# Softmax of an axial-attention block: eight biased exponentials on ScalarE with their sums, in place of one

**Profiler page.** How to read it: one execution, slowest core, us unless ns; L and a number is a source line. 1 busy time by engine, 2 the same in 40 slices (tenths; PEclk the granted TensorE clock), 3 DMA queues, 4 the chain that set the end, 5 groups by cost and what they waited for, 6 DMA issues and landing times.

```text
span 1865.4 us, 54544 instructions
## 1 busy us (share of the span) xinstructions
PE 1822.5 (98%) x18208; PEld 1657.8 (89%) x18208; DVE 1674.8 (90%) x2783; ACT 1283.1 (69%) x2508; POOL 691.2 (37%) x568
## 2 busy tenths in 40 slices
PE   7888999999999999999999999999999999999998
PEld 5677999999999999999999999999999999999877
DVE  6889999999999999999999999999999999999865
ACT  4767777777776777777777767776777777777631
POOL 1422433433333333333333333333333333333343
PEclk9999999999999999999999999999999999999999
DMA  4111112121211111111212121111111121212111
GB/s 131 41 31 41 61 51 69 49 69 49 69 44 59 54 59 59 59 59 49 69 49 69 49 67 43 62 55 59 59 59 59 49 69 49 69 46 67 38 60 50
DMA packets 54275, 107.26 MB, mean 58 GB/s; under 512 B 7632, under 2 KB 27088, under 8 KB 54224
## 3 DMA queue, kind: packets, MB, share of 16 engines
q1 hardware_dynamic: 54080, 106.56, 18.1%
q10 hardware_dynamic: 144, 0.02, 0.0%
HBM read 80.86 MB, written 25.69 MB: 57 GB/s over the span
## 4 chain that ended last, share of the span: by engine, by line
PE 92%; DVE 3%; issue 2%; DMA 1%; POOL 1%; ACT 1%; SPq 0%; DVEq 0%; ACTq 0%
PE ps_score L405 11%; PE ps_mlp L366 11%; PE ps_mlp L364 11%; PE ps_mlp L365 11%; PE ps_z L437 10%; PE ps_un L364 10%; PE ps_un L366 10%; PE ps_un L365 10%; PE ps_pt L416 6%; DVE z_lo L854 1%; DVE score L811 1%; DVE row_max L816 1%; PE ps_z L364 0%; DVE hid_hi L905 0%; ACT u L634 0%
## 5 line engine op out<-in xcount | busy, mean ns | idle before, releaser
L1032 POOL TENSOR_TENSOR xt_lo<-xt,xt_hi 128x512 fp32r<-128x512 f32 x112 | 144.1, 1287 | 439.9 <-ACT xt_hi L646 439.9
L634 ACT ACTIVATE u<-ps_un,u_bias 128x448 f32<-128x448 f32 x448 | 266.6, 634 | 27.6 <-PE ps_un L366 22.5
L854 DVE TENSOR_TENSOR z_lo<-ps_z,z_hi 128x448 fp32r<-128x448 f32 x448 | 256.9, 615 | 0.2 <-ACT z_hi L666 0.2
L364 PE MATMUL ps_un<-z_hi,o_lo 128*128 128x224 f32 x896 | 245.6, 274 | 9.6 <-DVE z_lo L854 7.9
L666 ACT ACTIVATE z_hi<-ps_z 128x448 fp32r<-128x448 f32 x448 | 220.5, 544 | 37.9 <-PE ps_z L437 33.9
L365 PE MATMUL ps_un<-z_lo,o_hi 128*128 128x224 f32 x896 | 245.9, 274 | 0.0
L366 PE MATMUL ps_un<-z_hi,o_hi 128*128 128x224 f32 x896 | 245.7, 274 | 0.0
L839 DVE TENSOR_TENSOR prob<-expd,row_rec 120x448 f32<-120x448 f32 x224 | 237.6, 1061 | 7.7
L1027 POOL TENSOR_TENSOR x_lo<-xs,x_hi 128x448 fp32r<-128x448 f32 x112 | 144.3, 1288 | 268.5 <-DVE x_hi L805 235.5
L405 PE MATMUL ps_score<-xs,u 128*56 128x56 f32 x7168 | 233.6, 218 | 0.3 <-issue 0.3
L405 PEld LDWEIGHTS ps_score<-xs,u 128*56 128x56 f32 x7168 | 204.4, 132 | 26.0 <-issue 0.7
(11 more groups left out here) (152 smaller groups left out, 4932.7 us busy)
## 6 DMA issues: line engine op xcount, KB each, us to landing
xs<-xseq SPq DMA_DIRECT2D x112, 224.0 KB, 2.7
xt<-xtok SPq DMA_DIRECT2D x224, 112.0 KB
x_tail<-xtail SPq DMA_DIRECT2D x53, 448.0 KB, 3.3
out<-net SPq DMA_DIRECT2D x53, 448.0 KB, 2.5
xs<-xtail SPq DMA_DIRECT2D x3, 448.0 KB, 3.9
out<-u SPq DMA_DIRECT2D x3, 448.0 KB, 2.7
ay<-wq SPq DMA_DIRECT2D x2, 256.0 KB, 4.1
ay<-wk SPq DMA_DIRECT2D x2, 256.0 KB, 5.0
```

Of the source, the lines that this page charges most:

```text
L364: mm(ps, w_lo, a_hi, start=first, stop=False)
L634: nc.scalar.activation(u[:, hs, :, h, :], ps_un[bk][:, 0:BLK].rearrange("p (s i) -> p s i", i=L), ACT.Identity, bias=u_bias[:, br, h:h + 1 ...
L854: nc.vector.tensor_tensor(weighed(z_lo, buf, k, sq), weighed_ps(sq), weighed(z_hi, buf, k, sq).bitcast(F32), ALU.subtract).then_inc(made, 1)
```

**Timings so far.**

| | before |
|---|---|
| time, median of 3 runs | 1865.17 us (1864.73 to 1865.34) |
| profiled execution's own time, and its span | 1867.22 us, 1865.4 us |
| granted TensorE clock, mean | 0.997 |
| busy: TensorE matmul | 1822.5 us (98%) |
| busy: VectorE | 1674.8 us (90%) |
| busy: ScalarE | 1283.1 us (69%) |
| busy: GpSimd | 691.2 us (37%) |
| mean DMA traffic | 58 GB/s |

**Computes.**

```python
def _mha(x, qw, qb, kw, kb, vw, vb, pw, pb, rel):
    q = _conv1x1(qw, qb, x).transpose(0, 2, 1, 3).reshape(Bx, Hx, NH, HD, Wx)
    k = _conv1x1(kw, kb, x).transpose(0, 2, 1, 3).reshape(Bx, Hx, NH, HD, Wx)
    v = _conv1x1(vw, vb, x).transpose(0, 2, 1, 3).reshape(Bx, Hx, NH, HD, Wx)
    att = jnp.einsum('bhndi,bhndj->bhnij', q, k) * HD ** (-0.5)
    att = jax.nn.softmax(att + bias[None, None], axis=-1)   # bias: rel, by i - j
    out = jnp.einsum('bhnij,bhndj->bhnid', att, v)
    out = out.reshape(Bx, Hx, Wx, NH * HD).transpose(0, 3, 1, 2)
    return _conv1x1(pw, pb, out) + x

ax, ay = jnp.split(x, 2, axis=1)
ax = _mha(ax, ...)
ay = _mha(ay.transpose(0, 1, 3, 2), ...).transpose(0, 1, 3, 2)
net = _conv1x1(cp_w, cp_b, jnp.concatenate([ax, ay], axis=1)) * ls1[None] + x
h = jax.nn.gelu(_conv1x1(m1_w, m1_b, net), approximate=False)
out = _conv1x1(m2_w, m2_b, h) * ls2[None] + net
```

**Change tried.** The subtraction of the row maximum and the summing of the exponentials leave VectorE. The maximum is written negated, and ScalarE runs eight exponentials of 120 x 56, each with one column of it as the bias and with the sum of its outputs accumulated into a column of row_sum. The tile `below` and the semaphores `shifted` and `summed` go.

```diff
-        below = sb("below", [QR, QW])
-        row_max = sb("row_max", [QR, 8])
+        row_least = sb("row_least", [QR, 8])
...
@@ -647,10 +644,14 @@
                                      xt[:, hs].rearrange("p a c -> p (a c)"), ACT.Copy).then_inc(xthi_made, 1)
 
             def exps(g):
-                act.wait_ge(shifted, g + 1)
+                act.wait_ge(maxed, g + 1)
                 if known(g):
                     act.wait_ge(prob_made, g)
-                nc.scalar.activation(expd[:, :], below[:, :], ACT.Exp).then_inc(exped, 1)
+                for n in range(8):
+                    at = slice(n * L, (n + 1) * L)
+                    last = nc.scalar.activation(expd[:, at], score[:, at], ACT.Exp, bias=row_least[:, n:n + 1],
+                                                accum_out=row_sum[:, n:n + 1])
+                last.then_inc(exped, 1)
 
             def probs_hi(g):
                 act.wait_ge(pt_done, g + 1)
@@ -807,29 +808,17 @@
             def softmax_a(g, br):
                 dve.wait_ge(s_done, g + 3)
                 if known(g):
-                    dve.wait_ge(shifted, g)
+                    dve.wait_ge(exped, g)
                 nc.vector.tensor_tensor(score[:, :].rearrange("p (h n j) -> p h n j", h=2, j=L),
                                         ps_score[0:QR, 0:QW].rearrange("p (h n j) -> p h n j", h=2, j=L),
                                         rel[:, br].unsqueeze(2).to_broadcast([QR, 2, SEQ, L]),
                                         ALU.add).then_inc(added, 1)
                 dve.wait_ge(added, g + 1)
-                nc.vector.tensor_reduce(row_max[:, :], score[:, :].rearrange("p (n j) -> p n j", j=L), AX_X,
-                                        ALU.max).then_inc(maxed, 1)
-
-            def softmax_b(g):
-                dve.wait_ge(maxed, g + 1)
-                if known(g):
-                    dve.wait_ge(exped, g)
-                nc.vector.tensor_tensor(below[:, :].rearrange("p (n j) -> p n j", j=L),
-                                        score[:, :].rearrange("p (n j) -> p n j", j=L),
-                                        row_max[:, :].unsqueeze(2).to_broadcast([QR, 8, L]),
-                                        ALU.subtract).then_inc(shifted, 1)
+                nc.vector.tensor_reduce(row_least[:, :], score[:, :].rearrange("p (n j) -> p n j", j=L), AX_X,
+                                        ALU.max, negate=True).then_inc(maxed, 1)
 
             def softmax_c(g):
                 dve.wait_ge(exped, g + 1)
-                nc.vector.tensor_reduce(row_sum[:, :], expd[:, :].rearrange("p (n j) -> p n j", j=L), AX_X,
-                                        ALU.add).then_inc(summed, 1)
-                dve.wait_ge(summed, g + 1)
                 if known(g):
                     dve.wait_ge(prob_made, g)
                 nc.vector.reciprocal(row_rec[:, :], row_sum[:, :]).then_inc(inverted, 1)
@@ -923,7 +912,6 @@
                     ahead = later is not None or k < 3
                     if ahead:
                         softmax_a(g + 1, (cur if k < 3 else later)[0])
-                        softmax_b(g + 1)
                     if k > 0:
                         weighed_lo(g - 1, k - 1, buf)
                     elif known(q):
@@ -968,7 +956,6 @@
                                             ALU.mult).then_inc(bias_prep, 1)
             dve.wait_ge(rel_in, 16 * T * NH)
             softmax_a(0, attended(0)[0])
-            softmax_b(0)
             dve.wait_ge(o_prep, 1)
             for b in range(T):
                 nc.vector.tensor_scalar(o_bias[:, b, :], ps_mlp[0][:, b * NH:(b + 1) * NH],
```

More of the change, by code:

```diff
@@ L165, in axial_block_kernel @@
         maxed = sem("maxed")
-        shifted = sem("shifted")
         exped = sem("exped")
-        summed = sem("summed")
         inverted = sem("inverted")
```

**Estimate beforehand.** TensorE, busy 98% of the span, was taken to set the pace. A third-quad stall of 1.7 us in each of 50 phases, 85 us, added to 1865 gave 1950 us, range 1890 to 2080 us.

**Outcome.** The kernel now needs 8.0% more time.

| | before | after |
|---|---|---|
| time, median | 1865.26 us (4 runs) | 2016.31 us (4 runs, 2011.38 to 2017.84) |
| ratio | | 1.0799, 95% interval 1.0782 to 1.0817 |
| profiled execution's own time, and its span | 1867.22 us, 1865.4 us | 2014.99 us, 2013.2 us |
| granted TensorE clock, mean | 0.997 | 0.992 |
| from the first to the last load of the Gelu table in the phases with MLP work (49 phases) | 1564.9 us | 1693.8 us |

The account below looks back on a forecast made before the run.

Parts of the forecast that it names:

- ScalarE being full in every quad: Slow case: each exponential and its sum run one after the other at 0.5 us; the time passes 2080 us.
- The price of the block: Eight exponentials with sums on ScalarE: 2.4 to 3.2 us a quad, say 2.8, which is 2.2 us more than now.
- The price of a sum: Handing each sum to row_sum on ScalarE: half to all of a 203 ns 1-wide operation, eight times a quad.
- that branch: Case in which the eight sums cost nothing: third-quad stall 0.6 us, time 1895 us.
- The third quad: Exponentials ahead of table load and Gelu evictions: 2.2 us added, slack 0.5 us, TensorE stalls 1.7 us in each phase.
- In three quads of four ScalarE has idle time to take this: Outside the third quad, ScalarE's idle time was to take the 2.2 us added a quad.
- The first phases: Six phases without MLP work, TensorE about 80% busy: the work leaving VectorE brings at most 10 us.

**Why the prediction came out inside its range, and where it missed.**

The prediction was 1950 us, within 1890 to 2080 us, and slower; measured were 2016.31 us, a ratio of 1.0799. The main cause is the one it named: the eight exponentials with their sums hold ScalarE, in its fixed order, for some 2 us longer a quad, and the work that stands behind them on ScalarE is late for TensorE. It was shown by adding that occupancy alone: the kernel before, with six idle 56-wide exponentials with sums behind its one exponential and everything else unchanged, took 2008.76 us. In the phases with MLP work that kernel loses 134.6 us and the changed one 128.9 us. But the whole loss was 151 us where 85 were forecast: one path was foreseen, and neither the delay that goes through GpSimd nor the loss in the first phases was. That 2016 us still lies in the range is in part luck, for the upper end of 2080 us stood for ScalarE being full in every quad, which did not happen: the first and the fourth quad kept their length.

- **The price of the block: near, by two errors that cancel.** It was put at 2.4 to 3.2 us, 2.8 in the sum; it takes 2.7 us, in steps of 0.325 us. Eight exponentials without sums were put at 1.6 us, in steps of 0.2 us, and take 1.95 us; the eight sums were put at 0.8 to 1.6 us and add 0.75 us. An exponential of 56 columns with a bias takes 333 ns (about 300 were forecast) and a new one can start 0.23 us after it, as the kernel with eight exponentials and no accumulated sums shows (1.95 us for eight). The page "ScalarE: Activation LUTs" of the Trainium skill, section "What ACT_TABLE_LOAD costs", gives 280 ns and 0.833 ns a column for an operation with a bias by pointer, less 93 ns of overlap: by it an estimate of 327 ns, and a step of 0.234 us. This case's traces agree, with 333 ns and 0.23 us.
- **The price of a sum: too high.** It was put at 0.1 to 0.2 us each, from a 1-wide operation. The read of the accumulator is an instruction of 193 ns, but adds only 0.09 us to a step. Even so, with the sums left out on ScalarE and made again on VectorE the kernel took 1944.74 us, 72 us less than the changed one. For sums that cost nothing 1895 us had been forecast; that branch missed by 50 us. Its third quad is 1.2 us longer, not 0.6, with waits of 0.73 us a phase for the low part of net, which VectorE adds behind its wait for the exponentials; and it loses another 19.2 us ahead of the first table load.
- **The third quad: right.** A stall of 1.7 us a phase was forecast behind the table load and the Gelu evictions; the matmul that needs the first evicted bank starts 1.76 us later, and the quad is 1.84 us longer (11.65 against 9.81 us). TensorE stands for the bank 1.10 us, and 0.27 us earlier in the quad for the low part of net, a second path that the forecast did not have. With one exponential the old way in this quad alone the time was 1941.56 us, and 0.48 us of the quad's loss stayed, by the second path.
- **"In three quads of four ScalarE has idle time to take this": this step failed.** The second quad is 0.82 us longer, 40 us over the 49 phases. ScalarE has idle time in the first quad; what was overlooked is its order. Its cast for mo stands behind the exponentials, GpSimd needs that cast for a subtraction, and GpSimd's x_lo for TensorE's next queries stands behind this subtraction. Moving x_hi alone ahead of the exponentials gained nothing (2014.06 us); with the mo cast moved ahead as well the quad was back at 7.38 us and the time was 1971.37 us. The delay also makes GpSimd's x_lo run beside VectorE's own subtraction for mo, and both then run longer: x_lo 1.52 us in place of 1.15 us, VectorE's 0.97 us in place of 0.61 us. By these rows my estimate is that the overlap makes 0.4 of the 0.82 us; no run separates it.
- **The first phases: the wrong sign.** A gain of at most 10 us was forecast for the six phases without MLP work, because VectorE gets lighter there. They end 14.5 us later (190.06 against 175.61 us). Of the other 6 us up to the first table load, 4.1 us fall into the second quad of the first phase with MLP work (11.53 against 7.38 us), where TensorE waits 1.93 us for x_lo, and the rest is the longer block of exponentials ahead of the load. The scores behind the six phases, before and after, and that wait:

```profile
175.61 1.04 PE L405 MATMUL ps_score<-xs,u 128*56 128x56 f32 x32
```

```profile
190.06 1.04 PE L402 MATMUL ps_score<-xs,u 128*56 128x56 f32 x32
...
200.43 0.44 PE L361 MATMUL ps_un<-x_hi,u_lo 128*128 128x448 f32 x1 [1.93 <-POOL x_lo L1014]
```

The windows of the first 200 us, before and after (us of PE, PEld, DVE, ACT and POOL busy, granted clock, DMA share, GB/s):

```profile
0.00:100.00 100.00, 79.42 (x840) 65.09 (x841) 75.03 (x131) 58.63 (x110) 31.24 (x28) 0.97 0.29 81
100.00:200.00 100.00, 88.52 (x1068) 76.45 (x1067) 88.16 (x156) 71.20 (x145) 25.79 (x22) 1.00 0.15 43
```

```profile
0.00:100.00 100.00, 78.72 (x768) 63.45 (x768) 48.59 (x99) 73.37 (x266) 23.52 (x24) 0.90 0.26 76
100.00:200.00 100.00, 82.46 (x986) 69.40 (x984) 55.99 (x111) 90.53 (x358) 28.61 (x21) 0.97 0.14 39
```

VectorE gets lighter indeed, from 88 to 56 us in the second hundred, but ScalarE fills up, from 71 to 91 us. Occupancy alone (six idle exponentials behind the one) makes the first table load 9.9 us later and the six phases 5.5 us longer. The rest goes together with the probabilities, which come later when they stand behind eight exponentials: TensorE waits for them 16.7 us in all, 24 times, nearly all of it in these phases, and before 0.2 us. That they make the whole rest was not separated by a run. The lower clock of the first hundred us (0.90 against 0.97) is a smaller part: the changed kernel took 2015 to 2018 us in three runs with a mean clock of 0.992 and 2011.38 us in the one with 0.997, and with x_hi moved to VectorE, at a clock of 1.00 and 0.97 in the two windows, the first table load was still 15.9 us late.

The sum with what was measured: 49 x 1.84 = 90 us for the third quad, 49 x 0.82 = 40 us for the second (the traces have 128.9 us for both), 20.5 us up to the first table load, less 1.6 us behind the last: 147.8 us in the profiled executions, 151 us by the medians. The forecast had 85, 0 and 0. The closing test is the kernel in which only these places were mended (one exponential in the third quad, the mo and x_hi casts and the addition of net ahead of the exponentials or of the wait for them): 1887.28 us, 1.0100 of the kernel before, although ScalarE is busy for 306 us more than before. Some 20 us of the loss remain, 13.2 us of them ahead of the first table load.

**What to carry to other kernels.**

Idle time of an engine in a stretch says what it can take up, but not where: for each operation that would stand behind the longer one, follow in order who waits for it, through the other engines' own lists (here ScalarE's cast, GpSimd's subtraction, GpSimd's next subtraction, TensorE), and compare the added time with the slack at the end of that chain. Splitting an operation to get a bias or a sum for each part is paid by the part: eight parts of 56 columns with sums took 2.7 us where one operation of 448 columns took 0.57 us. Where such a split is wanted, it belongs behind the operations that others wait for.

**What the runs showed of the hardware that was not expected.**

An ACTIVATE with an accumulated sum shows as two instructions, the second an ACTIVATION_READ_ACCUMULATOR of 120 x 1 and 193 ns. It starts 0.23 us after the operation of 333 ns, ahead of its end, and the next operation starts 0.09 us after it; so the sum costs 0.09 us each, half of its duration.

Subtractions of VectorE and GpSimd that ran at the same time took longer here: VectorE's for mo took 0.61 us with no operation of GpSimd beside it (50 of 50 in the kernel before) and 0.99 us in the changed kernel, where in all 50 phases GpSimd worked beside it. Not every overlap does this: in the changed kernel the multiplication of the probabilities took 0.63 us with GpSimd beside it or not, in the kernel before 0.63 us without and 1.24 us with. What decides it was not tested.
